# Attention scores contracted over 32 partition rows instead of 16

## What was changed

The score product reads all 32 partitions of the head's strip in both operands, the 16 rows of the head and the 16 rows of zeros. The result is the same sum. Nothing else changes: the same instructions, columns, banks and waits.

```diff
                     for j, at in blocks:
                         for i, head in enumerate(unit_heads(n)):
-                            rows = slice(QUAD * (head % 4), QUAD * (head % 4) + HD)
+                            rows = slice(QUAD * (head % 4), QUAD * (head % 4) + QUAD)
                             last = nc.tensor.matmul(bank[:, i, at:at + N - P * j],
                                                     qk[rows, HG + g, P * j:P * j + P], qk[rows, g, P * j:N],
                                                     start=True, stop=True)
```

## What the kernel has to compute

```python
def tower(x, ...):                      # x: [4, 1024, 192]
    h = tokenizer(x)                    # conv, pointwise, relu, pool by 2, fft2, layernorm -> [4, 512, 192]
    h = h + attention(layernorm(h))
    h = h + ffn(layernorm(h))           # top-1 routing over 8 experts, plus a scan feature
    return h

def attention(x):                       # 12 heads of dimension 16, causal
    q, k, v = heads(x @ Wq.T), heads(x @ Wk.T), heads(x @ Wv.T)
    q, k = taylor_exp(q), taylor_exp(k) # [1, x/2, (x outer x)/(sqrt(2)*4)]
    num = einsum('bhlD,bhldD->bhld', q, cumsum(k * v))
    den = einsum('bhlD,bhlD->bhl', q, cumsum(k)) + 1e-12
    return (num / den) @ Wo.T
```

## Where the time went without the edit

| what | value |
|---|---|
| time, median of 3 runs | 489.43 us (488.39 to 496.58) |
| profiled execution: time, span | 487.07 us, 485.3 us |
| mean granted TensorE clock over the span | 0.831 |
| TensorE (PE) busy | 432.4 us, 89% |
| VectorE (DVE), ScalarE (ACT), GpSimd (POOL) busy | 253.1, 155.7, 84.7 us |
| scores (L1363) of all images, busy on PE, forms into `ring` | 59.8 us |
| scores into `upper` | 23.5 us |
| values (L1379), busy on PE | 52.2 us |

### Profiler output for the unedited kernel

One profiled execution on the slowest core, in us unless ns is written; L12 is line 12 of the kernel. 1 busy time (PEld: TensorE's weight loads), 2 busy tenths in 40 slices (PEclk: granted clock), 3 DMA queues, 4 the chain that ended last, 5 costly groups with the idle time before them and its releaser, 6 DMA issues.

```text
span 485.3 us, 8346 instructions
## 1 busy us (share of the span) xinstructions
PE 432.4 (89%) x2944; PEld 296.2 (61%) x2945; DVE 253.1 (52%) x851; ACT 155.7 (32%) x306; POOL 84.7 (17%) x121
## 2 busy tenths in 40 slices
PE   7998999989999989988998999777799999999274
PEld 4566754338472358553677333656798999998262
DVE  6689136971189921686014250323544555655884
ACT  1011304552226532159322445002523434434000
POOL 1000001430004510024000223710141212212100
PEclk9999997559995569999997555766989999999755
DMA  8776200011000000063000000223052122121514
GB/s 283 279 262 230 86 1 1 1 60 28 1 0 1 1 1 2 0 244 147 2 0 1 1 1 0 83 75 85 18 155 60 48 48 58 38 63 42 129 41 130
DMA packets 26405, 32.85 MB, mean 68 GB/s; under 512 B 13972, under 2 KB 23252, under 8 KB 25796
## 3 DMA queue, kind: packets, MB, share of 16 engines
q1 hardware_dynamic: 22980, 27.68, 17.8%
q0 software_dynamic: 1872, 3.88, 2.4%
q10 hardware_dynamic: 1520, 0.86, 0.6%
HBM read 26.94 MB, written 7.78 MB: 72 GB/s over the span
## 4 chain that ended last, share of the span: by engine, by line
PE 73%; DVE 11%; ACT 4%; another core or an unknown queue 3%; issue 3%; POOL 2%; DMA 2%; DVEq 0%; ACTq 0%; POOLq 0%
PE upper L1379 9%; PE upper L1506 8%; PE ring L1363 8%; PE ring L1492 7%; PE ring L1277 5%; PE ring L1496 4%; ACT probs L615 3%; PE ring L1283 3%; POOL probs L558 2%; PE upper L1205 2%; PE ring L1251 2%; PE ring L1217 2%; PE upper L1331 2%; PE upper L1312 2%
## 5 line engine op out<-in xcount | busy, mean ns | idle before, releaser
L558 POOL TENSOR_SCALAR_AFFINE_SELECT probs<-probs 128x256 f32<-128x256 f32 (+1 forms) x72 | 43.5, 605 | 255.3 <-ACT probs L615 254.9
L615 ACT ACTIVATE probs<-ring,ones 128x768 f32<-128x768 f32 (+1 forms) x54 | 51.9, 993 | 39.6 <-PE ring L1363 28.6
L1363 PE MATMUL ring<-qk 16*128 16x512 f32 (+3 forms) x276 | 59.8, 722 | 2.5 <-ACT probs L615 2.5
L1379 PE MATMUL upper<-probs,va 128*32 128x512 f32 (+3 forms) x384 | 52.2, 658 | 9.2 <-POOL probs L558 9.1
L700 ACT ACTIVATE probs<-ring,qk 128x128 f32<-128x128 f32 x138 | 38.0, 375 | 61.0 <-PE ring L1496 36.8
L1506 PE MATMUL upper<-w,probs 128*128 x276 | 50.6, 335 | 3.2 <-DVE probs L1014 3.2
L1363 PEld LDWEIGHTS ring<-qk 16*128 16x128 f32 x276 | 26.4, 274 | 36.3 <-ACT probs L615 31.8
L1506 PEld LDWEIGHTS upper<-w,probs 128*128 128x128 f32 x276 | 45.6, 194 | 4.0 <-issue 3.7
L745 DVE SCALAR_TENSOR_TENSOR wide<-w,wdw,wide 128x512 f32<-128x512 f32 (+1 forms) x42 | 42.7, 1056 | 0.6
L1492 PE MATMUL ring<-xsT,qk 128*128 128x128 f32 x276 | 37.9, 289 | 0.6 <-ACT xsT L692 0.6
L857 DVE RECIPROCAL rden<-upper 128x24 f32<-128x24 f32 x8 | 2.5, 308 | 67.9 <-PE upper L1312 43.9
(11 more groups left out here) (301 smaller groups left out, 684.4 us busy)
## 6 DMA issues: line engine op xcount, KB each, us to landing
w<-in_w SPq DMA_DIRECT2D x1, 4608.0 KB, 13.3
w1a<-in_w1a SPq DMA_DIRECT2D x1, 3072.0 KB, 10.5
tokens_by_expert<-in_empty_rows SPq DMA_DIRECT2D x1, 2254.0 KB, 11.5
probs<-tokens_by_expert SPq DMA_DIRECT2D x23, 96.0 KB
w<-in_x SPq DMA_DIRECT2D x4, 512.0 KB, 3.7
w<-in_x SPq DMA_DIRECT2D x8, 256.0 KB, 4.8
w1b<-in_w1b SPq DMA_DIRECT2D x1, 1536.0 KB, 14.6
x_all<-ffn_by_token SPq DMA_DIRECT2D x4, 384.0 KB, 4.6
```

Of the source, the lines that this page charges most:

```text
L558: nc.gpsimd.affine_select(diag, diag, heads + [[1, P]], ALU.is_ge, minus_one, base=0, channel_multiplier=-1).then_inc(p_ready, 1)
L615: nc.scalar.activation(squares(n), score_bank(b, n)[:, :, 0:unit_width(n)], ACT.Square, bias=ones[:, 0:1], scale=0.25).then_inc(sq_done, 1)
L1363: last = nc.tensor.matmul(bank[:, i, at:at + N - P * j], qk[rows, HG + g, P * j:P * j + P], qk[rows, g, P * j:N], start=True, stop=True)
L1379: last = nc.tensor.matmul(att[g % 2][QUAD * q:QUAD * q + QUAD, P * j:N], va[:, j, h, :], squares(u)[:, i, at:at + N - P * j], start=(j == ...
```

## A guess before measuring

The prediction took TensorE to bound the attention stages wherever its clock is low. Gains of 9.3 + 9.2, about 1 and 3 to 8 us were taken as about 22: 489.4 - 22 = 467 us, range 460 to 491 us.

## Measured

Run time went down by 5.4%.

The changed kernel takes 461.95 us (median of 3 runs, 460.22 to 464.47), against 489.43 us before. The ratio is 0.9455, with a 95% interval of 0.9383 to 0.9526, so the kernel is about 5.5% faster. Ratios here compare, of each kernel, only the executions within 1.5% of its fastest, while medians are over all. The profiled execution took 461.95 us, with a span of 460.1 us, where it was 485.3 us. The mean granted clock rose from 0.831 to 0.914. The instructions of each engine and their order are unchanged.

What follows compares the result with a forecast made beforehand.

Steps and rivals of the forecast that it cites:

- The direct cost: Score products in attention: a product over more rows is no dearer by itself (881 against 923 ns at low clock), so zero.
- Twice the rows hold the clock: Attention score products: 32 rows instead of 16 are enough to keep TensorE at 2.4 GHz; 467 us, 0.52 for over 2% faster.
- no change: Chief rival: zeros count for nothing or the rows do not matter, so time stays 489 us; 0.43 for within 2%.
- image 2 as the sign: Image 2's attention ran the same work at 1.00 in 22.25 us, so this work can live at the high level.
- the clock's return behind products over all 128 rows: After scores and values at 1.2 GHz, TensorE came back to 2.4 GHz soon after full 128-row products followed.
- its way to the slow side: Image 2's attention, whose clock held without the change, falls like the others: 489.4 + 9.3 = 498.7 us; 0.05 for over 2% slower.
- The sum, 22 us: Total gain over images 0, 1 and 3 and the first products afterwards: about 22 us, 489.4 - 22 = 467 us.
- 9.3 + 9.2 us: Attention of images 0 and 1: the low clock's cost against image 2's 22.25 us, expected to be gained.
- 3 to 8 us: Image 3's attention, which starts at the low clock and has two banks: estimated gain out of its 36.00 us.
- The 1 us behind the stages: First products after the attention of images 0 and 1: a gain of about 1 us together.

## Afterwards

### Why the prediction was right

**Main cause.** The kernel got 27.5 us faster by the medians, 25.2 us by the spans of the profiled executions, because TensorE runs the attention of images 0, 1 and 3 at 2.4 GHz (granted clock 1.00) for all or most of it, where it ran at 1.2 GHz (0.50). The three stages went from 31.59, 31.44 and 36.00 us to 23.11, 23.13 and 27.36 us, which is 25.4 us. Image 2, at 1.00 in both kernels, took 22.25 us in both. The products themselves cost the same with 16 and with 32 rows: 1136 ns at the low clock and 639 ns at the high one, for 512 columns. And where the clock is high, a stage is as short with 16 rows: image 2 of the kernel before, and images 0 and 1 at 23.10 and 23.09 us when only the first four of their 18 units had 32 rows.

**The direct cost is zero.** The prediction took it so from a 32-row product elsewhere, and that held to the nanosecond in products of the same shape.

**Twice the rows hold the clock.** The prediction called this a bet, at 0.52 against 0.43 for no change, with image 2 as the sign that this work can live at the high level. It came out so, but no row of the trace before could tell that 32 rows suffice, so that part of the hit was luck. The runs show it as cause and not as coincidence. With 32 rows in the first four of the 18 units only, images 0 to 2 held and image 3 stayed low (471.4 us). With 32 rows in all but the first four, each image fell or was low at its start and came back (467.15 us). With 24 rows the time was 470.99 us. With 32 rows in image 1 alone, image 0 fell and image 1 held. The prediction also argued from the clock's return behind products over all 128 rows. Such products alone are not enough: with three of them ahead of every unit of 16-row scores, image 1 ran at 0.54 and took 55.71 us.

**What image 2 stood for.** The reading that the work can live at the high level was right, but the level of a 16-row stage is not fixed. With 32 rows in image 1 alone, image 2 with its 16 rows fell and took 30.86 us, and the total stayed at 489.22 us. The prediction had named this fall as its way to the slow side, at 9.3 us; the measured loss was 8.6 us. It did not come in the changed kernel, where image 2 has 32 rows itself. The kernel before also has more than one level: of twenty further executions three took 479.6 to 481.9 us, at a mean granted clock of 0.858 to 0.860, most 486 to 493 us, and three 496.6 to 498.5 us at 0.816 to 0.820. As an estimate, had image 0 of the traced execution run as in the changed kernel, its span would be 485.3 - 8.5 = 476.8 us at a mean of 0.858, close to the first group. So probably a stage more or less at the high clock makes these levels; they have no traces, and it is not shown.

**The sum, 22 us, was short by 3 us against the spans.** Images 0 and 1 were put at 9.3 + 9.2 us, as if they would become as short as image 2. They gave 8.48 + 8.31, because the last values wait for the last mask on GpSimd, which took 1.43 us in images 0 and 1 where it took 0.65 in image 2. That is 0.78 of the 0.86 us by which these stages are longer. VectorE is busier in them (21.8 us against 15.2, with the next image's transform); that this is what slows the mask is not shown. The 1 us behind the stages did not come: TensorE was busy for only 1.60 of 4.00 us at the end of image 0's attention, and the clock was at 0.65 in the next 4 us. Image 3 was put at 3 to 8 us and gave 8.64, because its clock came back early in the stage and did not fall again. The terms as written add up to 22.5 to 27.5 us, and the prediction took "about 22", below its own terms. With the middle of the bounds for image 3 they give 25.0 us, as good as the 25.2 us of the spans, but only because the errors cancel: 1.7 us too much for images 0 and 1 and 1 us behind the stages, against 3.1 us too little for image 3. The remaining 2 us between spans and medians lie in the kernel before, whose median of 489.43 us stands above its profiled 487.07.

**A page on the clock.** The page "TensorE: Matmul & The Clock Gate" of the Trainium skill (section What's actually happening) says that the granted clock is set by how busy TensorE has been recently, at one of two levels. The two levels are in these traces, with values between them only where a window spans a switch. Busy time as the profile counts it is not enough, though: from 84 to 88 us the kernel before was busy for 4.00 of 4.00 us and stayed at 0.50, while the changed kernel was busy for 3.23 of 4.00 us and stayed at 1.00. Where page and trace differ, the measurement decides.

**What stays open.** The runs tell that rows in the score products change the clock, in both directions and in steps; why a 16-row stage sometimes holds was not settled, and each kernel has one trace only. No other way to keep the clock up was found: filler products over all 128 rows ahead of the scores broke the packing of four strips and lost the clock all the same (545.8 us with them ahead of all units, 502.07 us ahead of the first four). Zeros in the added rows were enough; rows of data were not tried.

### What to carry to other kernels

Where TensorE is fully busy at a granted clock of 0.50, look at the rows that its products take, not only at idle gaps. Padding a short contraction with rows of zeros that lie there already cost nothing here (1136 and 639 ns either way) and was worth 25 us. Don't credit one stage with a gain from the clock by itself: the change in image 1 alone gave 7.75 us there, the next stage was 8.61 us longer, and the time stayed at 489.22 us, so judge by all stages at once.

### What the runs showed of the hardware that was not expected

- The level of one and the same stage is not fixed. The 16-row stage of image 2 took 22.25 us in the kernel before and 30.86 us in the one where only the stage ahead of it had been sped up. With one trace of each, that the earlier stage decides it is not shown.
- Zeros count. Score rows that contribute nothing to the sum changed the granted clock as the number of rows grew: time 489.3 us with 16 rows, 470.99 with 24 and 461.95 with 32.
- Full-row products between packed small ones are expensive: 1.59 us more for two units of scores with three short fillers ahead of each, 0.86 us for the fillers and 0.73 us for the split burst. They did not hold the clock dependably either: with fillers ahead of every unit, image 1 ran at 0.54 for 55.71 us with TensorE busy for 55.44 of them.
